# Contiguous pieces of 4 KB in place of 32 KB in the DRAM-to-DRAM copies of expert weights

**Trace summary.** One profiled execution on the slowest core, in us unless ns is written; L12 is line 12 of the kernel. 1 busy time (PEld: TensorE's weight loads), 2 busy tenths in 40 slices (PEclk: granted clock), 3 DMA queues, 4 the chain that ended last, 5 costly groups with the idle time before them and its releaser, 6 DMA issues.

```text
span 1585.5 us, 30130 instructions; the slowest of 8 cores (1571.1 to 1585.5 us)
## 1 busy us (share of the span) xinstructions
PE 1394.9 (88%) x9725; PEld 811.8 (51%) x9725; DVE 484.5 (31%) x1003; ACT 602.0 (38%) x848; POOL 292.2 (18%) x394
## 2 busy tenths in 40 slices
PE   1887887998889988999789899999999999997883
PEld 1443222465556654444334587777777764433331
DVE  5673378611111112554320132111111110131324
ACT  4554775197889984232200142111111112211120
POOL 2000366000000000000040100000000004464663
PEclk9999899999999999999889999999999999999986
DMA  9978658999999999755769789799999999999987
GB/s 233 222 163 111 80 80 107 118 109 107 118 110 191 159 123 117 197 148 151 167 158 209 153 160 216 141 185 198 191 208 180 205 328 304 317 304 312 295 253 248
DMA packets 61114, 292.40 MB, mean 184 GB/s; under 512 B 12072, under 2 KB 16168, under 8 KB 41520
## 3 DMA queue, kind: packets, MB, share of 16 engines
q0 software_dynamic: 39088, 182.39, 68.4%
q1 hardware_dynamic: 18576, 96.48, 18.5%
q10 hardware_dynamic: 3312, 11.61, 2.0%
HBM read 376.82 MB, written 97.55 MB: 299 GB/s over the span
## 4 chain that ended last, share of the span: by engine, by line
PE 71%; DMA 9%; issue 7%; DVE 6%; ACT 4%; POOL 3%; DVEq 0%; ACTq 0%; SPq 0%; POOLq 0%
PE PS L1300 27%; PE PS L1134 8%; PE PS L1250 7%; PE PS L1154 7%; PE PS L1184 7%; PE PS L1096 4%; PE PS L1047 3%; DMA ring<-w_bf 3%; PE PS L1076 2%; ACT A_T L689 2%; DMA x_in<-x_full 2%; DMA g<-eo 2%; DMA out<-bt 2%; DVE stats L771 1%; PE PS L1311 1%
## 5 line engine op out<-in xcount | busy, mean ns | idle before, releaser
L1300 PE MATMUL PS<-ring,hTs 128*128 x2944 | 368.3, 270 | 5.8 <-issue 1.7
L1300 PEld LDWEIGHTS PS<-ring,hTs 128*128 128x128 bf16 x2944 | 281.3, 96 | 83.1 <-issue 20.8
L689 ACT ACTIVATE A_T<-PS,ebias 128x1024 bf16<-128x1024 f32 x256 | 263.9, 1113 | 81.0 <-PE PS L1134 80.2
L1154 PEld LDWEIGHTS PS<-V,A_T 128*128 128x128 bf16 x2048 | 140.1, 100 | 84.8 <-issue 35.0
L1154 PE MATMUL PS<-V,A_T 128*128 128x129 bf16 x2048 | 166.2, 225 | 17.1 <-issue 16.7
L1300 PE MATMUL PS<-ring,a_sp 128*128 x644 | 161.3, 392 | 16.3 <-DMA ring<-w_bf 15.4
L1134 PE MATMUL PS<-q,K 128*128 128x512 bf16 x512 | 158.2, 391 | 14.8 <-issue 8.4
L746 ACT ACTIVATE sg<-PS 128x128 f32<-128x128 f32 x184 | 51.1, 278 | 313.6 <-PE PS L1300 313.6
L1004 DVE TENSOR_TENSOR at<-sg,PS 128x128 bf16<-128x128 f32 x184 | 52.9, 287 | 322.4 <-ACT sg L746 317.2
L760 ACT ACTIVATE eo_st<-PS 128x512 f32<-128x512 f32 x92 | 54.8, 597 | 191.9 <-PE PS L1300 96.7
L1250 PE MATMUL PS<-hT,ring 128*128 128x512 bf16 x512 | 116.5, 389 | 8.1 <-issue 7.3
(11 more groups left out here) (197 smaller groups left out, 1328.0 us busy)
## 6 DMA issues: line engine op xcount, KB each, us to landing
ring<-wgu POOLq DMA_DIRECT2D x52, 1024.0 KB, 18.9
ring<-w_bf SPq DMA_DIRECT2D x44, 1024.0 KB
w_bf<-wdn POOLq DMA_DIRECT2D x32, 1024.0 KB, 28.3
x_in<-x_full SPq DMA_DIRECT2D x16, 1024.0 KB, 10.1
g<-eo POOLq DMA_DIRECT2D x64, 256.0 KB
w_bf<-wgu POOLq DMA_DIRECT2D x12, 1024.0 KB, 11.8
x_t<-x_full SPq DMA_DIRECT2D x8, 1024.0 KB, 9.6
WoT<-woT POOLq DMA_DIRECT2D x1, 8192.0 KB, 71.2
```

What stands on the lines that cost most here:

```text
L689: e.activation(self.A_T[:, third], self.PS[:, half], AF.Exp, bias=self.ebias[:, 0:1], scale=SCL).then_inc(self.exp_out, 1)
L1154: ins = e.matmul(self.PS[:, o0:o0 + 129], self.A_T[:, a0:a0 + P], V[:, v0:v0 + 129], start=False, stop=(kc == 15 and qc % 2 == 1))
L1300: ins = e.matmul(out, stat, self.ring_bytes[:, bass.ds(at + first, 2 * width)].bitcast(BF16), **flags)
```

**Old kernel.**

| what | value |
|---|---|
| time, median of 3 | 1600.08 us |
| profiled execution: own time / span of its slowest core | 1587.12 us / 1585.5 us |
| spans of the eight cores | 1571.1 to 1585.5 us |
| TensorE busy / ScalarE / VectorE / GpSimd | 88% / 38% / 31% / 18% of the span |
| chain of waits: TensorE / DMA / issue | 71% / 9% / 7% |
| GpSimd's DMA queue | 39,088 packets, 182.39 MB, 68.4% of 16 engines |
| instruction queue (q8) | 96 packets, 1.57 MB, 0.4% |
| copies `w_bf<-wdn`, 32 of 1,024 KB | median 28.3 us from issue to landing |
| load `WoT<-woT`, one of 8,192 KB | 71.2 us from issue to landing |

**Computes.**

```python
# attention, x is (4, 2048, 2048), 16 heads of 128
q_lat = hidden @ Wq_down.T + bq_down
kv_lat = hidden @ Wkv_down.T + bkv_down
q = concat([q_half, rotary(q_half)]); k = concat([k_half, rotary(k_half)])
attn = softmax(einsum('bhqd,bhkd->bhqk', q, k) / sqrt(128))
out = einsum('bhqk,bhkd->bhqd', attn, v) @ Wo.T + bo
# experts: E = 8, F = 1024, D = 2048, two experts per token
g = einsum('td,edf->tef', ht, w_gate); u = einsum('td,edf->tef', ht, w_up)
eo = einsum('tef,efd->ted', silu(g) * u, w_down)
moe = einsum('te,ted->td', w_dense, eo)
sh = silu(ht @ sw_gate) * (ht @ sw_up) @ sw_down
return moe + sh
```

**Patch.** The copy is written with an access pattern of three dimensions: of each of the 128 rows of 4,096 elements first the left half, row after row, and then the right half. A piece that is contiguous in DRAM is then 2,048 elements, 4 KB of bf16 on the side written. The data and where they lie afterwards are the same.

```diff
             kind, a, x = unit_at(W_BF[i])
-            e.dma_start(out=d["w_bf"][i], in_=d["wgu"][a, x] if kind == "gu" else d["wdn"][a, x]).then_inc(self.pre_sem[i % 3], 16)
+            src = d["wgu"][a, x] if kind == "gu" else d["wdn"][a, x]
+            e.dma_start(out=d["w_bf"][i].rearrange("p (c k) -> c p k", k=2048),
+                        in_=src.rearrange("p (c k) -> c p k", k=2048)).then_inc(self.pre_sem[i % 3], 16)
```

**After the run.** Change in run time: +9.7%.

The changed kernel took 1753.79 us, the median of 4 runs (1751.08 to 1756.35), against 1599.59 us before in the same session: a ratio of 1.0966, 95% interval 1.0945 to 1.0986. It is slower by 154 us where 30 us less were forecast. The profiled execution took 1751.08 us; the span of its slowest core, core 1 as before, is 1749.5 us. The ratios in this document leave out the executions that ran longer while the cores of one die showed a lower granted clock.

The account below looks back on a forecast made before the run. TensorE and ScalarE were taken to pace attention, with TensorE's stops due to large copy pieces; removing them saves 31 us, taken as 30, with later work following and copying costing nothing. Forecast 1570 us, between 1559 and 1592.

Parts of the forecast that it names:

- the term for the copying itself: Bulk copies: bytes stay the same, a 4 KB piece holds one of 16 engines 0.6 us; slightly lower copying rate costs nothing.
- the strongest way to the other side: Copies spread over few DMA engines, WoT lands after attention, projection waits: about 1650 us or more; slower by over 0.2%: 0.08.
- the 50 named as the least: Projection waiting for a late WoT: the slower case was put at about 1650 us or more.
- a test of the change: Mid-attention, WoT loads in 4 KB pieces with DMA as full: TensorE busy 78.41 of 82 us, so piece size makes stops.
- The slack: WoT lands some 60 us before it is needed; the last copies are used 300 us after they land.
- The stops of TensorE: In attention, TensorE idles 25.1 us in twelve stops without a releaser; the size of a piece seems to make them.
- The forecast gain of 30 us: Attention at 9.55 matmuls per us throughout: 161 us become 139, 66 become 57; 31 us go, taken as 30.
- waits for instructions: TensorE's stops in attention: its instruction queue, 96 packets of 16 KB on average, shares DMA engines that the copies keep full.

**Why the prediction failed.**

- **Main cause.** The new access pattern, 2 x 128 x 2,048, has an outer dimension of two, and by the counts of packets that put each copy on 2 of 16 DMA engines. Copies followed each other 14.8 us apart in place of 9.6, and everything that GpSimd issues behind them came late: the projection waited 112 us for its weight WoT, the shared expert started 53 us later behind the projection, and attention 26 us later. With the same 4 KB pieces on an outer dimension of 16 the kernel took 0.982 of the time before (0.973 to 0.992); with pieces of 32 KB on an outer dimension of 2 it took 1.086 (1.075 to 1.096). The outer dimension of the pattern, not the piece, makes the loss.
- **The step that failed** was the term for the copying itself, put at nothing: one piece of 4 KB was to hold "one of 16 engines" for 0.6 us, so that a copy would take about as long as before, and "a slightly lower copying rate costs nothing", since WoT would land well before its use. This took for granted that the new pattern spreads over all 16 engines, as the old one did. Copying took half as long again for each copy, WoT was issued 167 us later (636.63 us against 469.69) and landed 112 us after TensorE was ready for it. The prediction named this case itself, as the strongest way to the other side (an outer dimension of two spreads over few engines, WoT lands after attention, the projection waits, 1650 us or more), and gave a slower kernel a chance of 0.08. That mechanism is what happened; it cost 154 us, three times the 50 named as the least.
- **Where the evidence was weak.** WoT's load was read as a test of the change because its pieces have the same size. But its pattern has 128 rows outermost, the change's has 2. It tested the size of the piece and nothing of the spread. The slack was also read a little short, on the safe side: WoT landed 77 us before its use (541 and 618 us), not some 60.
- **What it left out.** The cost of a slow copy was looked for at WoT and at the copies' first use. GpSimd also waits for copies between the rotations, so attention began 26 us late, and the loads of the shared expert stand behind the last copy, another 53 us. With the new pattern on the first 13 copies alone attention again started 26 us late, and the kernel took 34 us more (21 to 46).
- **What was right.** The stops of TensorE do come from large pieces on full engines: 25.1 us of them on the slowest core before, none there after the change, 0.8 us with 4 KB pieces on all 16 engines at a DMA share of 1.01, and none above 0.3 us with large pieces on few engines. Attention went from 309 to 271 us. The forecast gain of 30 us was measured as 29 us (14 to 44) once the copies were spread; in the change it is there too and is covered by the losses.
- The Trainium skill states the rule. "DMA: Bandwidth & Descriptors", in the section on why a DMA increments its semaphore by 16, says that the number of engines is the largest number up to 16 that divides the outermost dimension larger than 1 of both access patterns; its rules for kernel authors add that an outer dimension below 16 confines the whole DMA to that many engines at most. The runs agree: 14 x 128 or 14 x 16 small packets for each copy with an outer dimension of 2, none with 16, and DMA shares of 0.37 to 0.49 with three copies under way. That the small packets fill the idle engines' queues is read from the counts; the profile lists no engine by itself.

What stays open: why the stops need large pieces and full engines together. That they are waits for instructions, as the prediction read them, fits the instruction queue on the same engines, but no run here separated that queue.

**What to carry to other kernels.**

Before a DMA's access pattern is reordered for smaller pieces, look at its outermost dimension and keep it large: here 16, and the 128 of WoT's load, kept all engines busy, and 2 did not. Then the size of a piece and the number of engines are changed separately. When a transfer gets slower while the DMA share falls (here from 1.00 to 0.43), suspect that it is spread over too few engines, and compare the counts of packets before and after. Ask as well what else the issuing engine does between the transfers: here GpSimd's rotations and the loads of two weights waited behind the copies. When another transfer in the trace is taken as a test of a change, compare its whole access pattern, not only the one property that the change is named for.

**What the runs showed of the hardware that was not expected.**

- A piece seems to move faster when few engines work. This is an estimate, which takes it that each copy under way has two engines to itself: 128 pieces of 4 KB on each of 2 engines land in about 44 us, 0.34 us a piece; with 4 KB pieces on all 16 engines a copy every 9.9 us brings each engine 16 pieces, 0.62 us a piece. At 0.62 us, three copies under way would follow each other 26 us apart (128 x 0.62 / 3); measured were 14.8.
- The engines that a copy does not use still got packets, by the counts: 88,704 more packets in all, 78,848 of them of some 4 bytes. GpSimd's issue of a copy grew with them, from 491 to 1,056 ns; with 4 KB pieces on an outer dimension of 16 it is 557 ns.
- Stops of TensorE that the profile gives no releaser for, 25.1 us in attention, vanish with smaller pieces in the bulk copies that GpSimd issues (0.8 us left, at a DMA share of 1.01), although TensorE reads none of these data in that stretch.
